# Softmax denominators of an attention block handled in two halves of four head pairs, and the first unit vectors moved behind the last sum of squares

## The chip, the cores and the metric

The kernel runs on one core of one Trainium2 chip. The metric is the device time of one execution in microseconds (us). The kernel before took 1274.05 us (median of 3 runs, 1270.75 to 1278.34). The trace shown here is of one further execution, which took 1274.77 us, 1273.0 us of them from its first to its last instruction. TensorE is called PE, VectorE DVE, ScalarE ACT, GpSimd POOL, SyncE SP. SP computes nothing here; it issues nearly all DMA transfers, in the order of its program.

## The reference

One transformer block in float32, on 32 sequences of 256 tokens with 128 features. Cut to what matters:

```python
x = tokens                                  # (32, 256, 128)
h = rmsnorm(layernorm(x)) * norm_w
q, k, v = h @ Wq, h @ Wk, h @ Wv            # 16 heads of 64
q, k = unit(q) * sq, unit(k) * sk           # each head's vector divided by its length, times a scale
sim = tanh(q @ k.T / 50) * 50 / 8
out = softmax(sim) @ v                      # exp(sim) @ v, divided by the row sums of exp(sim)
x = x + out @ Wo
x = x + ffn(layernorm(x))                   # binarized weights, 512 hidden, erf gelu
```

The row sums of exp(sim) are the denominators. Per group there are 512 query positions times 16 heads of them.

## The kernel before

A group is two sequences (512 tokens); there are 16. The 16 heads are 8 pairs of two heads. The program of each engine is written out in full, with no loops on the chip, and the engines meet through semaphores alone. Iteration g works on three groups at once: the attention of group g, the projections of group g+1 (PREP) and the end of group g-1 (FIN: output projection and feed-forward). It has 8 slots, one for each head pair. Each slot has 6 places; the table SLOTS (L43) says which job PE does at each. After place 0 of slot j come the scores of pair j (L711, `scores`), ahead of place 5 the denominators of pair j-1 (L716). The jobs: "x" transposes a normed input, "qk" and "v" are projections, "ss" the sums of squares of q and k, "pv" the product of probabilities and v, "wo" the output projection, "ta", "t2", "h", "y", "ty" the end of the block. A job takes one of three PSUM banks by its place (place modulo 3), and waits until ACT or DVE has copied out what stood there.

DVE works in the written order: behind each place it takes that job's bank, after place 0 it makes the unit vectors of the next pair (L872, `unit_vectors`; those of the next group's first pair after place 4 of slot 7), and then what the table VECTOR_WORK (L55) names for the slot and place. POOL adds the exponentials over the two key tiles (`key_sums`, L493), two instructions for each pair.

The denominators go this way. PE adds up `key_sums` of all 8 pairs into one PSUM tile, row j for pair j (L724; `start` at pair 0, `stop` at pair 7). This is complete only in slot 0 of the next iteration. DVE inverts the tile (`den_reciprocal`, L870, `rden`), SP writes the rows to DRAM (`dens_to_dram`, L379, `den_rows`) and loads them back spread over partitions (`load_dens`, L390, two buffers `dens`, each for two pairs), and DVE multiplies the outputs of two pairs at a time (`divide`, L895, steps 0 to 3). "wo" of that group, at place 3 of slot 3, waits for all four steps (L673).

The inverse lengths go a like way: "ss" to `sumsq` on DVE (L917, L919), to DRAM and back as `packed` (L347, L350), eight small DVE instructions at place 3 of slot 6 ("norms", L838 to L856), to DRAM (L356), and back spread over partitions as `norms` (`load_norms`, L370, two buffers). The load for pair j may start when the unit vectors of pair j-2 are made. All these transfers stand in one queue, SP's. At the start of the program, `first` on DVE makes the first group's unit vectors of pair 0 ahead of taking the last "ss".

Of the kernel before, what the change touches and what calls it, by code (L numbers as in the profile page):

```python
# [10 lines left out]
GROUPS = BATCH * SEQ // TOK  # L11
# [44 lines left out]
    (0, 5): ["den_reciprocal"],  # L56
    (1, 5): ["divide0"],
    (2, 1): ["divide1", "stats"],
    (2, 4): ["divide2"],
    (2, 5): ["divide3"],  # L60
    (3, 5): ["apply"],
    (5, 1): ["ln2_apply"],
    (6, 3): ["norms"],
# [117 lines left out]
def build(nc, x, wq, wkv, wo, w1, w2, vectors, sel32, out):  # L181
# [8 lines left out]
    with ExitStack() as ctx:  # L190
# [138 lines left out]
        def _(sp):  # L329
# [43 lines left out]
            def dens_to_dram(n, parity):  # L373

                sp.wait_ge(rden_ready, n + 1)
                for e in range(2):
                    for s in range(2):
                        c = 32 * (2 * e + s)
                        sp.dma_start(den_rows[parity, e, :, s, :], rden[c:c + PAIRS, :]).then_inc(dens_out, 16)  # L379

            def load_dens(n, parity, k):

                if k == 0:
                    sp.wait_ge(dens_out, n * 64 + 64)
                if k >= 2:

                    sp.wait_ge(o_divided, n * 4 + (k - 1))
                for e in range(2):
                    rows = den_rows[parity, e, 2 * k:2 * k + 2, :, :]
                    sp.dma_start(dens[k % 2][e * DH:(e + 1) * DH, :, :, :], rows.partition_broadcast(DH))\  # L390
                        .then_inc(dens_loaded[k % 2], 16)
# [15 lines left out]
            def iteration(g, b, prep, fin):  # L407
# [8 lines left out]
                if fin:  # L416
                    dens_to_dram(g - 1, 1 - b)
                    load_dens(g - 1, 1 - b, 0)
                    load_dens(g - 1, 1 - b, 1)
                load_norms(g, 4, 1 - b)  # L420
                if fin:
                    load_dens(g - 1, 1 - b, 2)
                    load_dens(g - 1, 1 - b, 3)
                for j in range(5, PAIRS):
                    load_norms(g, j, 1 - b)
# [14 lines left out]
            def last():  # L440
                dens_to_dram(GROUPS - 1, 1)
                for k in range(PAIRS // 2):
                    load_dens(GROUPS - 1, 1, k)
                taken(sp, last_job("ty", 0))
                store(GROUPS - 1)
                sp.wait_ge(stored, 16 * GROUPS)
# [171 lines left out]
        def _(pe):  # L618
# [97 lines left out]
            def denominators(g, j):  # L716
                if j == 0 and not (isinstance(g, int) and g == 0):
                    pe.wait_ge(rden_ready, g)

                pe.wait_ge(sums_ready, g * (2 * PAIRS) + (2 * j + 2))  # L720
                for s in range(2):
                    for e in range(2):
                        q = 32 * (2 * e + s)
                        mm = nc.tensor.matmul(den_ps[q:q + 32, 0:SEQ], den_sel[j], key_sums[j % 2][:, s, e, :],  # L724
                                              start=(j == 0), stop=(j == PAIRS - 1))
# [53 lines left out]
        def _(dve):  # L779
# [84 lines left out]
            def den_reciprocal(n):  # L864

                dve.wait_ge(den_done, n * PAIRS + PAIRS)
                if not (isinstance(n, int) and n == 0):

                    dve.wait_ge(dens_out, n * 64)
                nc.vector.reciprocal(rden[:, :], den_ps[:, 0:SEQ]).then_inc(rden_ready, 1)  # L870
# [79 lines left out]
            def first():  # L950
# [6 lines left out]
                for kind, i in FIRST:  # L957
# [6 lines left out]
                    if (kind, i) == ("ss", 3):  # L964
                        ln1_stats(1)
                        inverse_norms(0)
                        unit_vectors(0, 0, 0)
# [3 lines left out]
            def iteration(g, b, prep, fin):  # L971
                for j in range(PAIRS):
                    for place, part in enumerate(slot_jobs(j, prep, fin)):
# [11 lines left out]
                        for what in VECTOR_WORK.get((j, place), ()):  # L985
# [4 lines left out]
                            elif what == "den_reciprocal":  # L990
                                if fin:
                                    den_reciprocal(g - 1)
                            elif what.startswith("divide"):
                                if fin:
# [9 lines left out]
            def last():  # L1004
                take(last_job("pv", PAIRS - 1), "pv", PAIRS - 1, GROUPS - 1, 1)
                den_reciprocal(GROUPS - 1)
                for k in range(PAIRS // 2):
# [57 lines left out]
```

## Time and profile before

| | |
|---|---|
| median of 3 runs | 1274.05 us |
| profiled execution | 1274.77 us, span 1273.0 us |
| PE busy | 1164.7 us, 91% of the span |
| ACT, DVE, POOL busy | 919.6, 646.1, 444.9 us |
| granted clock of PE, mean | 0.976 of full speed |

An iteration in the middle lasts about 74 us. The iteration that the rows below are taken from has its first scores at 555.50 us and the next iteration's at 629.79 us. Busy time of PE is that of modelled, overlapping instructions; what it idles, and for whom, is read from the gaps that the trace puts ahead of an instruction.

### The profile page before, as it was taken

The numbers are of one execution on the slowest core, as the hardware profiler recorded it, in microseconds if no ns is written. First come the engines' busy times: TensorE is split into PE (matmuls) and PEld (weight loads), VectorE is DVE, ScalarE is ACT, GpSimd is POOL, SyncE is SP. The second block draws the span as 40 slices with busy tenths as digits, with TensorE's granted clock in tenths as the row PEclk, the third lists the DMA queues.
The fourth block names the chain that finished last, engine by engine and source line by source line (L and its number), as shares of the span: only waits on it lengthen the run. The fifth ranks groups of instructions, "written<-read, shape, count | busy, mean of one in ns | idle before, by whom it ended". The sixth has DMA issues, their size and how long they took to land.

```text
span 1273.0 us, 20352 instructions
## 1 busy us (share of the span) xinstructions
PE 1164.7 (91%) x7560; PEld 566.5 (44%) x7560; DVE 646.1 (51%) x936; ACT 919.6 (72%) x1251; POOL 444.9 (35%) x551
## 2 busy tenths in 40 slices
PE   5797999999999999999999999999999999997765
PEld 1344444444444444444444444444444444444432
DVE  4444564555455455455545555464555555454522
ACT  6696778886877788686778858778786777875340
POOL 0242434334252433434243332434325243333310
PEclk9898999999999999999999999999999999998887
DMA  3314426071442607143351713426062352606220
GB/s 107 100 53 103 102 65 167 24 182 48 110 102 77 155 26 189 39 123 89 86 146 41 173 37 102 112 64 167 24 164 63 98 116 65 159 24 162 55 69 24
DMA packets 81984, 121.18 MB, mean 95 GB/s; under 512 B 8768, under 2 KB 39872, under 8 KB 81888
## 3 DMA queue, kind: packets, MB, share of 16 engines
q1 hardware_dynamic: 81072, 119.09, 37.1%
q8 instruction: 62, 1.02, 0.4%
q10 hardware_dynamic: 816, 0.80, 0.2%
q14 instruction: 34, 0.28, 0.1%
HBM read 112.90 MB, written 6.95 MB: 94 GB/s over the span
## 4 chain that ended last, share of the span: by engine, by line
PE 58%; DMA 17%; DVE 12%; ACT 6%; issue 4%; SPq 2%; POOL 1%; DVEq 0%; ACTq 0%; POOLq 0%
PE score L711 13%; PE work L668 11%; PE work L648 9%; DMA dens<-den_rows 9%; PE work L629 9%; PE work L653 4%; DMA norms<-norm_rows 4%; PE work L659 3%; PE den_ps L724 3%; DVE o_sb L895 3%; DVE units L887 3%; PE work L693 2%; DMA den_rows<-rden 2%; DMA norm_rows<-rnorm 2%; ACT probs L591 2%
## 5 line engine op out<-in xcount | busy, mean ns | idle before, releaser
L493 POOL TENSOR_TENSOR key_sums<-probs 128x512 f32<-128x512 f32 x256 | 332.0, 1319 | 595.4 <-ACT probs L596 593.3
L591 ACT ACTIVATE probs<-score 128x1024 f32<-128x1024 f32 x256 | 259.7, 1029 | 124.3 <-PE score L711 124.1
L711 PE MATMUL score<-units 64*128 64x256 f32 x2048 | 263.1, 397 | 26.7 <-DVE units L887 26.7
L539 ACT ACTIVATE squares<-work 128x512 f32<-128x512 f32 x256 | 155.1, 606 | 150.3 <-PE work L648 147.5
L596 ACT ACTIVATE probs<-probs 128x1024 f32<-128x1024 f32 x256 | 258.5, 1073 | 0.2
L668 PE MATMUL work<-probs,v_sb 128*64 128x256 f32 x2048 | 249.7, 386 | 0.5 <-ACT raw L560 0.5
L711 PEld LDWEIGHTS score<-units 64*128 64x128 f32 x2048 | 191.9, 191 | 102.9 <-issue 53.4
L887 DVE TENSOR_TENSOR units<-raw,norms 128x1024 f32<-128x1024 f32 x128 | 185.5, 1449 | 42.8 <-DMA norms<-norm_rows 42.8
L921 DVE COPY o_sb<-work 128x512 f32<-128x512 f32 x128 | 88.3, 690 | 222.2 <-PE work L668 221.9
L668 PEld LDWEIGHTS work<-probs,v_sb 128*64 128x64 f32 x2048 | 135.8, 137 | 115.0 <-issue 58.7
L895 DVE TENSOR_TENSOR o_sb<-o_sb,dens 128x1024 f32<-128x1024 f32 x64 | 84.6, 1323 | 74.6 <-DMA dens<-den_rows 74.5
L629 PE MATMUL work<-o_sb,wo_sb 128*128 128x512 f32 x240 | 109.4, 610 | 11.2 <-DVE o_sb L895 10.7
L648 PE MATMUL work<-xT_hi,w_hi 128*128 128x512 f16 x256 | 99.7, 389 | 2.1 <-DVE xT_lo L907 1.7
L648 PE MATMUL work<-xT_lo,w_hi 128*128 128x512 f16 x256 | 98.3, 384 | 0.0
L648 PE MATMUL work<-xT_hi,w_lo 128*128 128x512 f16 x256 | 97.9, 383 | 0.0
L552 ACT ACTIVATE v_sb<-work 128x512 f32<-128x512 f32 x128 | 76.9, 618 | 24.8 <-PE work L653 24.7
L562 ACT ACTIVATE raw<-work,small 128x512 f32<-128x512 f32 x128 | 89.2, 697 | 0.0
L464 POOL TENSOR_TENSOR mom<-stat 128x4 f32<-128x4 f32 x32 | 16.5, 515 | 197.8 <-DVE stat L942 169.6
L724 PE MATMUL den_ps<-key_sums,consts 128*32 128x256 f32 x1024 | 81.8, 390 | 2.2 <-POOL key_sums L493 2.2
L560 ACT ACTIVATE raw<-work 128x512 f32<-128x512 f32 x128 | 77.5, 606 | 0.0
L629 PEld LDWEIGHTS work<-o_sb,wo_sb 128*128 128x128 f32 x240 | 45.6, 195 | 70.3 <-issue 70.3
L659 PE MATMUL work<-squares,consts 128*32 128x512 f32 x512 | 67.5, 598 | 6.1 <-ACT squares L539 6.0
(87 smaller groups left out, 1032.0 us busy)
## 6 DMA issues: line engine op xcount, KB each, us to landing
norms<-norm_rows SPq DMA_DIRECT2D x256, 256.0 KB, 4.9
dens<-den_rows SPq DMA_DIRECT2D x128, 256.0 KB, 4.7
x_in<-in_tokens_dram SPq DMA_DIRECT2D x16, 256.0 KB, 3.6
residual<-in_tokens_dram SPq DMA_DIRECT2D x16, 256.0 KB, 2.9
out_dram<-out_sb SPq DMA_DIRECT2D x16, 256.0 KB, 2.2
sum_rows<-sumsq SPq DMA_DIRECT2D x68, 16.0 KB
packed<-sum_rows SPq DMA_DIRECT2D x17, 64.0 KB, 1.8
norm_rows<-rnorm SPq DMA_DIRECT2D x17, 64.0 KB, 1.6
```

The lines of the kernel that those rows point to most:

```text
L493: nc.gpsimd.tensor_tensor(key_sums[b][:, s, :, :], tiles[:, :, 0, :], tiles[:, :, 1, :], ALU.add)\
L539: return nc.scalar.activation(squares[:, n % SQUARES, :], work[:, job.bank, :], ACT.Square)
L591: nc.scalar.activation(probs[j % 2][s][:, :], score[:, s, :], ACT.Tanh, scale=1.0 / SOFTCLAMP).then_inc(scores_taken, 1)
L596: nc.scalar.activation(probs[j % 2][s][:, :], probs[j % 2][s][:, :], ACT.Exp, scale=SOFTCLAMP * DH ** -0.5).then_inc(probs_ready, 1)
L629: return nc.tensor.matmul(bank, wo_sb[:, j, :], o_sb[:, o_place(j, parity), :], start=(j == 0), stop=(j == PAIRS - 1))
L648: mm = nc.tensor.matmul(bank, w[:, col:col + P], xt[:, :], start=(s == 0), stop=(s == 2))
L659: mm = nc.tensor.matmul(bank[32 * c:32 * c + 32, :], sum_sel[i], squares[:, rank(4 * i + c, group) % SQUARES, :], start=True, stop=True)
L668: mm = nc.tensor.matmul(bank[e * DH:(e + 1) * DH, s * SEQ:(s + 1) * SEQ], v_sb[parity][:, s * KT + kt, (2 * i + e) * DH:(2 * i + e + 1) * DH],
L711: mm = nc.tensor.matmul(score[:, s, c:c + SEQ], keys, units[j % 2][own, 0, s * SEQ:(s + 1) * SEQ], start=True, stop=True)
L724: mm = nc.tensor.matmul(den_ps[q:q + 32, 0:SEQ], den_sel[j], key_sums[j % 2][:, s, e, :], start=(j == 0), stop=(j == PAIRS - 1))
L887: nc.vector.tensor_tensor(units[j % 2][:, :, :], raw[:, t:t + 2, :], norms[j % 2][:, :, :], ALU.mult)\
L895: nc.vector.tensor_tensor(o, o, dens[k % 2][:, :, :, :], ALU.mult).then_inc(o_divided, 1)
```

## The change

PE's denominators now make two sums of four pairs each (`start` at pairs 0 and 4, `stop` at 3 and 7), in the same PSUM tile. Each half is inverted by a reciprocal of the whole tile, its four rows of each block are written to DRAM, and two loads of `dens` follow. The half of pairs 0 to 3 is inverted in slot 4 of its own iteration, and divided in slots 5 and 6. The half of pairs 4 to 7 is inverted in slot 0 of the next iteration, as all were before, and divided in slots 1 and 2. PE waits for the first half's reciprocal ahead of the denominators of pair 4. In `first`, the unit vectors of pair 0 now stand behind the last "ss".

```diff
 VECTOR_WORK = {
-    (0, 5): ["den_reciprocal"],
-    (1, 5): ["divide0"],
+    (0, 5): ["reciprocal1"],
+    (1, 5): ["divide2"],
...
-            def dens_to_dram(n, parity):
+            def dens_to_dram(n, parity, half):
-                sp.wait_ge(rden_ready, n + 1)
+                sp.wait_ge(rden_ready, n * 2 + half + 1)
                 for e in range(2):
                     for s in range(2):
-                        c = 32 * (2 * e + s)
-                        sp.dma_start(den_rows[parity, e, :, s, :], rden[c:c + PAIRS, :]).then_inc(dens_out, 16)
+                        c = 32 * (2 * e + s) + 4 * half
+                        sp.dma_start(den_rows[parity, e, 4 * half:4 * half + 4, s, :], rden[c:c + 4, :])\
+                            .then_inc(dens_out, 16)
             def load_dens(n, parity, k):
-                if k == 0:
-                    sp.wait_ge(dens_out, n * 64 + 64)
-                if k >= 2:
-                    sp.wait_ge(o_divided, n * 4 + (k - 1))
+                if k % 2 == 0:
+                    sp.wait_ge(dens_out, n * 128 + (k // 2 + 1) * 64)
+                if n or k >= 2:
+                    sp.wait_ge(o_divided, n * 4 + k - 1)
...
                 if fin:
-                    dens_to_dram(g - 1, 1 - b)
-                    load_dens(g - 1, 1 - b, 0)
-                    load_dens(g - 1, 1 - b, 1)
-                load_norms(g, 4, 1 - b)
-                if fin:
+                    dens_to_dram(g - 1, 1 - b, 1)
                     load_dens(g - 1, 1 - b, 2)
                     load_dens(g - 1, 1 - b, 3)
-                for j in range(5, PAIRS):
-                    load_norms(g, j, 1 - b)
+                load_norms(g, 4, 1 - b)
+                load_norms(g, 5, 1 - b)
+                load_norms(g, 6, 1 - b)
+                dens_to_dram(g, b, 0)
+                load_dens(g, b, 0)
+                load_dens(g, b, 1)
+                load_norms(g, 7, 1 - b)
...
             def denominators(g, j):
                 if j == 0 and not (isinstance(g, int) and g == 0):
-                    pe.wait_ge(rden_ready, g)
+                    pe.wait_ge(rden_ready, g * 2)
+                if j == PAIRS // 2:
+                    pe.wait_ge(rden_ready, g * 2 + 1)
...
-                                              start=(j == 0), stop=(j == PAIRS - 1))
+                                              start=(j % (PAIRS // 2) == 0), stop=(j % (PAIRS // 2) == PAIRS // 2 - 1))
...
-            def den_reciprocal(n):
-                dve.wait_ge(den_done, n * PAIRS + PAIRS)
+            def den_reciprocal(n, half):
+                dve.wait_ge(den_done, n * PAIRS + (half + 1) * PAIRS // 2)
...
                     if (kind, i) == ("ss", 3):
                         ln1_stats(1)
                         inverse_norms(0)
-                        unit_vectors(0, 0, 0)
+                unit_vectors(0, 0, 0)
                 signs_out()
```

The order of PE, ACT and POOL stays; that of DVE and SP moves. DVE in slots 1 to 3 of an iteration, from the first `sumsq` (L917, later L923) to the unit vectors ahead of "wo", before (L895 is `divide`):

```order
L917 TENSOR_SCALAR sumsq<-work 128x512
L895 TENSOR_TENSOR o_sb<-o_sb,dens 128x1024
L887 TENSOR_TENSOR units<-raw,norms 128x1024
L895 TENSOR_TENSOR o_sb<-o_sb,dens 128x1024
L824 BN_STATS stat<-x_in 128x6 x4
L921 COPY o_sb<-work 128x512
L895 TENSOR_TENSOR o_sb<-o_sb,dens 128x1024
L919 SCALAR_TENSOR_TENSOR sumsq<-work,sumsq 128x512
L895 TENSOR_TENSOR o_sb<-o_sb,dens 128x1024
L887 TENSOR_TENSOR units<-raw,norms 128x1024
```

The same stretch of DVE now (L901 is `divide`):

```order
L923 TENSOR_SCALAR sumsq<-work 128x512
L901 TENSOR_TENSOR o_sb<-o_sb,dens 128x1024
L893 TENSOR_TENSOR units<-raw,norms 128x1024
L901 TENSOR_TENSOR o_sb<-o_sb,dens 128x1024
L830 BN_STATS stat<-x_in 128x6 x4
L927 COPY o_sb<-work 128x512
L925 SCALAR_TENSOR_TENSOR sumsq<-work,sumsq 128x512
L893 TENSOR_TENSOR units<-raw,norms 128x1024
```

Two of the four divisions have left; the second `sumsq` and the unit vectors no longer stand behind one. DVE in slots 5 and 6, from the transposed "t2" (x2T) to the start of the inverse lengths ("norms", rnorm), before:

```order
L905 CAST x2T_hi<-work 128x512
L907 TENSOR_TENSOR x2T_lo<-work,x2T_hi 128x512
L887 TENSOR_TENSOR units<-raw,norms 128x1024
L921 COPY o_sb<-work 128x512
L838 TENSOR_SCALAR rnorm<-packed 128x128
L846 SCALAR_TENSOR_TENSOR newton<-rnorm 128x128
```

The same stretch of DVE now, from the reciprocal of the first half (L876) on:

```order
L876 RECIPROCAL rden<-den_ps 128x256
L925 SCALAR_TENSOR_TENSOR sumsq<-work,sumsq 128x512
L893 TENSOR_TENSOR units<-raw,norms 128x1024
L953 TENSOR_SCALAR residual<-x,mom,rstd 128x128 x4
L927 COPY o_sb<-work 128x512
L925 SCALAR_TENSOR_TENSOR sumsq<-work,sumsq 128x512
L911 CAST x2T_hi<-work 128x512
L913 TENSOR_TENSOR x2T_lo<-work,x2T_hi 128x512
L901 TENSOR_TENSOR o_sb<-o_sb,dens 128x1024
L893 TENSOR_TENSOR units<-raw,norms 128x1024
L927 COPY o_sb<-work 128x512
L901 TENSOR_TENSOR o_sb<-o_sb,dens 128x1024
```

One division now stands ahead of the unit vectors of pair 7, one between the take of "pv" 5 (L927) and the inverse lengths, which follow. SP from the write of the denominators to the write of the sums of squares, before:

```order
L379 DMA den_rows<-rden 8x256 x4
L390 DMA dens0<-den_rows 64x1024 x2
L390 DMA dens1<-den_rows 64x1024 x2
L370 DMA norms0<-norm_rows 64x2x512 x2
L390 DMA dens0<-den_rows 64x1024 x2
L390 DMA dens1<-den_rows 64x1024 x2
L370 DMA norms1<-norm_rows 64x2x512 x2
L370 DMA norms0<-norm_rows 64x2x512 x2
L370 DMA norms1<-norm_rows 64x2x512 x2
L347 DMA sum_rows<-sumsq 8x512 x4
```

The same stretch of SP now:

```order
L380 DMA den_rows<-rden 4x256 x4
L392 DMA dens0<-den_rows 64x1024 x2
L392 DMA dens1<-den_rows 64x1024 x2
L371 DMA norms0<-norm_rows 64x2x512 x2
L371 DMA norms1<-norm_rows 64x2x512 x2
L371 DMA norms0<-norm_rows 64x2x512 x2
L380 DMA den_rows<-rden 4x256 x4
L392 DMA dens0<-den_rows 64x1024 x2
L392 DMA dens1<-den_rows 64x1024 x2
L371 DMA norms1<-norm_rows 64x2x512 x2
L348 DMA sum_rows<-sumsq 8x512 x4
```

Four writes and four loads now stand ahead of the last load of `norms`, that for pair 7, and of the sums.

## Rows read from the trace of the kernel before

**Rows 1.** Groups by line and shape: count, busy, mean ns, idle before and its releasers.

```profile
L629 PE MATMUL work<-o_sb,wo_sb 128*128 128x512 f32 x240 | 109.4, 610 | 11.2 <-DVE o_sb L895 10.7
...
L653 PE MATMUL work<-w_hi,xT_hi 128*128 128x512 f16 x128 | 50.1, 391 | 11.7 <-DVE sumsq L919 8.6 <-ACT raw L560 1.5 <-ACT raw L562 0.6
...
L870 DVE RECIPROCAL rden<-den_ps 128x256 f32<-128x256 f32 x16 | 28.1, 1757 | 9.1 <-PE den_ps L724 9.1
```

**Rows 2.** Timeline of PE, one iteration: start, us, line, tiles, [idle before <-releaser].

```profile
584.38 7.10 PE L629 MATMUL work<-o_sb,wo_sb 128*128 128x512 f32 x16 [0.45 <-DVE o_sb L895]
...
600.40 0.64 PE L724 MATMUL den_ps<-key_sums,consts 128*32 128x256 f32 x8
...
616.99 0.39 PE L687 MATMUL work<-x2T_hi,sgn1T 128*128 128x512 f16 x1
...
629.79 2.00 PE L711 MATMUL score<-units 64*128 64x256 f32 x16 [0.83 <-DVE units L887]
```

**Rows 3.** Timeline of DVE, the same iteration.

```profile
611.69 1.55 DVE L887 TENSOR_TENSOR units<-raw,norms 128x1024 f32<-128x1024 f32 x1
615.57 0.69 DVE L921 COPY o_sb<-work 128x512 f32<-128x512 f32 x1 [2.33 <-PE work L668]
...
620.32 0.29 DVE L856 SCALAR_TENSOR_TENSOR rnorm<-newton,rnorm 128x128 f32<-128x128 f32 x1
...
627.66 2.07 DVE L887 TENSOR_TENSOR units<-raw,norms 128x1024 f32<-128x1024 f32 x1
```

**Rows 4.** Timeline of POOL, the same iteration.

```profile
609.66 2.50 POOL L493 TENSOR_TENSOR key_sums<-probs 128x512 f32<-128x512 f32 x2 [5.11 <-ACT probs L596]
616.28 2.55 POOL L493 TENSOR_TENSOR key_sums<-probs 128x512 f32<-128x512 f32 x2 [4.12 <-ACT probs L596]
```

**Rows 5.** Timeline of SP's issues, the same iteration.

```profile
567.93 2.39 SPq L390 DMA_DIRECT2D dens<-den_rows  x4
570.37 1.25 SPq L370 DMA_DIRECT2D norms<-norm_rows  x2
```

**Rows 6.** Tile norms, 570 to 572 us: the two loads issued behind four of dens.

```profile
DMA to landing us min/median/max: 6.0/6.2/6.5
```

**Rows 7.** DMA from 251 to 254.6 us: queue packets, MB, share; issues, median us to landing.

```profile
q8 instruction: 1, 0.02, 2.3%
...
norm_rows<-rnorm SPq DMA_DIRECT2D x1, 64.0 KB, 3.3
```

**Rows 8.** DMA from 620.4 to 622.3 us: the same write, in the iteration of rows 2.

```profile
norm_rows<-rnorm SPq DMA_DIRECT2D x1, 64.0 KB, 1.5
```

**Rows 9.** DMA from 608 to 610 us.

```profile
q8 instruction: 1, 0.02, 3.6%
```

**Rows 10.** Timeline of PE, at the start and at the end of iteration 0.

```profile
43.17 0.61 PE L653 MATMUL work<-w_hi,xT_hi 128*128 128x512 f16 x1 [4.66 <-DVE sumsq L919]
...
111.16 3.78 PE L711 MATMUL score<-units 64*128 64x256 f32 x16 [6.77 <-DVE units L887]
```

**Rows 11.** Timeline of PE: "wo" in iteration 9 and in the last iteration.

```profile
734.15 8.58 PE L629 MATMUL work<-o_sb,wo_sb 128*128 128x512 f32 x16 [0.76 <-DVE o_sb L895]
...
1181.47 8.49 PE L629 MATMUL work<-o_sb,wo_sb 128*128 128x512 f32 x16 [4.65 <-DVE o_sb L895]
```

**Rows 12.** Timeline of PE, the last group's "wo".

```profile
1237.47 7.78 PE L629 MATMUL score<-o_sb,wo_sb 128*128 128x512 f32 x12 [10.30 <-DVE o_sb L895]
1245.74 1.98 PE L629 MATMUL score<-o_sb,wo_sb 128*128 128x512 f32 x4 [0.48 <-DVE o_sb L895]
```

**Rows 13.** Timelines of DVE and of SP at the last group's division.

```profile
1236.10 1.22 DVE L895 TENSOR_TENSOR o_sb<-o_sb,dens 128x1024 f32<-128x1024 f32 x1 [7.10 <-DMA dens<-den_rows]
1238.49 1.23 DVE L895 TENSOR_TENSOR o_sb<-o_sb,dens 128x1024 f32<-128x1024 f32 x1 [1.16 <-DMA dens<-den_rows]
...
1229.04 1.30 SPq L379 DMA_DIRECT2D den_rows<-rden  x4
1231.36 9.47 SPq L390 DMA_DIRECT2D dens<-den_rows  x8
```

More of the change, by code:

```diff
@@ L55 @@
 VECTOR_WORK = {
-    (0, 5): ["den_reciprocal"],
-    (1, 5): ["divide0"],
-    (2, 1): ["divide1", "stats"],
-    (2, 4): ["divide2"],
-    (2, 5): ["divide3"],
+    (0, 5): ["reciprocal1"],
+    (1, 5): ["divide2"],
+    (2, 1): ["divide3", "stats"],
     (3, 5): ["apply"],
+    (4, 5): ["reciprocal0"],
     (5, 1): ["ln2_apply"],
+    (5, 5): ["divide0"],
+    (6, 2): ["divide1"],
     (6, 3): ["norms"],
@@ L440, in last @@
             def last():
-                dens_to_dram(GROUPS - 1, 1)
-                for k in range(PAIRS // 2):
-                    load_dens(GROUPS - 1, 1, k)
+                dens_to_dram(GROUPS - 1, 1, 1)
+                load_dens(GROUPS - 1, 1, 2)
+                load_dens(GROUPS - 1, 1, 3)
                 taken(sp, last_job("ty", 0))
@@ L862, in inverse_norms @@
                     norm_newton(r, step)
-            def den_reciprocal(n):
-                dve.wait_ge(den_done, n * PAIRS + PAIRS)
-                if not (isinstance(n, int) and n == 0):
-                    dve.wait_ge(dens_out, n * 64)
+            def den_reciprocal(n, half):
+                dve.wait_ge(den_done, n * PAIRS + (half + 1) * PAIRS // 2)
+                if n or half:
+                    dve.wait_ge(dens_out, n * 128 + half * 64)
                 nc.vector.reciprocal(rden[:, :], den_ps[:, 0:SEQ]).then_inc(rden_ready, 1)
@@ L989, in iteration @@
                                     ln2_apply(g - 1)
-                            elif what == "den_reciprocal":
-                                if fin:
-                                    den_reciprocal(g - 1)
-                            elif what.startswith("divide"):
-                                if fin:
+                            elif what.startswith("reciprocal"):
+                                if step == 0:
+                                    den_reciprocal(g, 0)
+                                elif fin:
+                                    den_reciprocal(g - 1, 1)
+                            elif what.startswith("divide"):
+                                if step < 2:
+                                    taken(dve, job_of(g, "pv", 2 * step, prep, fin))
+                                    taken(dve, job_of(g, "pv", 2 * step + 1, prep, fin))
+                                    divide(g, b, step)
+                                elif fin:
                                     if step == 3:
@@ L1005, in last @@
                 take(last_job("pv", PAIRS - 1), "pv", PAIRS - 1, GROUPS - 1, 1)
-                den_reciprocal(GROUPS - 1)
-                for k in range(PAIRS // 2):
+                den_reciprocal(GROUPS - 1, 1)
+                for k in range(2, PAIRS // 2):
                     if k == PAIRS // 2 - 1:
```

## The prediction

> **What bounds the kernel now.** I read the waits of PE first, then PE's timeline over one iteration, then the timelines of DVE, POOL and SP over the same stretch, then the two ends of the program. In the middle PE runs almost without a gap: over the 74 us of the iteration shown it waits 0.45 us at "wo" for the divisions and 0.83 us at the next group's first scores for unit vectors [rows 2], and about as little at the few other places. So a shorter chain of denominators can give back only what PE waits for it, and a longer chain of something else shows at once where its cover is thin. The grouped lines price the first: over the whole run "wo" waited 10.7 us for divisions, and "v" 8.6 us for a `sumsq` on DVE [rows 1], which in slot 2 stands behind a division that waits for its load.
>
> The sum is made against the profiled execution, 1274.77 us, which lies 0.7 us above the median of the runs, 1274.05.
>
> **Waits that go in iterations 1 to 14.** Of the 10.7 us, 4.65 belong to the last iteration [rows 11]; of the 8.6 us, 4.66 to the start [rows 10]. What is left is 6.05 + 3.94 = 10.0 us. The two divisions that stay in slots 1 and 2 are served by the first round of loads (issued at 567.93 here, [rows 5]) as the first two were; the second round, which ended last, is gone, and "wo" has some 7 us to spare. In one iteration the waits also slowed PE: "wo" took 8.58 us there [rows 11] against 7.10 [rows 2]. That is 1.5 more. Together -11.5.
>
> **The last iteration.** PE has no projections there and runs into the chain: 4.65 us of wait, then a "wo" of 8.49 us [rows 11]. The wait goes whole, since both divisions that remain come ahead of it. The length falls to between 8.49 and 7.10; PE will have just worked, so I take 1.3 off. Together -5.95.
>
> **The end.** For the last group, writing the rows out begins at 1229.04 and the loads at 1231.36; the first two divisions come at 1236.10 and 1238.49, the other two wait for a second round [rows 13], and "wo" ends at 1245.74 + 1.98 = 1247.72 [rows 12]. Now half of "wo" can run while the rows travel, and the two divisions left fall on 1236.10 and 1238.49. Eight of the 16 instructions are then left: four from 1237.47, four from 1239.8. At the 0.65 us of the first twelve (7.78 / 12) they end near 1242.7, at the speed of the last four at 1241.8, and at twice that time near 1245.4. So the gain is 2.3 to 5.9; PE will have idled ahead of them as it did ahead of the twelve, so I take -4.5.
>
> **The start.** The 4.66 us of wait [rows 10] go, as "ss" is taken at once. But the transposes and scores behind need DVE's work that follows the same unit vectors, and these come no sooner. PE then idles later instead. Bounds: -4.66, and +1.8 if the scores then run as after the idling at 111.16 (3.78 us against 2.00, [rows 2, 10]). I take 0.
>
> **What is added on DVE.** 16 more reciprocals of 1.757 us [rows 1], 28 us. The first half's sum is complete at 600.40 + 0.64 [rows 2], so its reciprocal ends near 602.9, where DVE would otherwise wait for "ss". PE needs it only a slot later. I cost it at 0; without that cover it is 1.8 us an iteration. PE's added wait has only the projections and scores of slot 5 behind it, and is met long before. SP's 64 more writes (1.30 us for four, [rows 13]) fall where SP waits anyway.
>
> **The load for pair 7, now behind four loads.** From 602.9 it takes 2.32 us to the first load of `dens` (1231.36 - 1229.04, [rows 13]): 605.2. Four issues take 2.39 [rows 5], then come the two of `norms`, until 608.9. Issued like this behind four of `dens`, such a pair landed 6.0 to 6.5 us after issue [rows 6]: some 614.7. The unit vectors of pair 7, so far at 611.69 [rows 3], come then and end near 616.0. The take of "pv" 5 (0.69, [rows 3]) follows and ends at 616.7. PE's "h" at 616.99 [rows 2] needs that bank. It fits, by 0.3 us. It doesn't fit where something delays the load. Such a thing is in the trace: where a packet of the instruction queue lay in the same stretch, the write of `norm_rows` took 3.3 us to land [rows 7], else 1.5 [rows 8]. Between the places that answer to 605 and 614 us of this iteration I find such a packet in 5 of 14 iterations; this is one [rows 9]. A delay of 1.8 costs PE 1.5; unit vectors that slip past 616.28 meet POOL's two `key_sums` [rows 4] and end some 2.4 us later than PE can bear. I take 1.6 in each of the 5: +8. The bounds are 0 and 14 times 2.4 = +34.
>
> **The inverse lengths, now behind a division.** They end at 620.32 + 0.29 [rows 3]. A division of 1.23 us [rows 13] now comes ahead, and it begins within POOL's 616.28 to 618.83 [rows 4]. Unit vectors that began at 611.69, beside POOL's pair of 609.66, took 1.55 us [rows 3, 4]. If the division isn't held, the chain is 0.6 us late, since the small instructions then run clear of POOL; if it is held and POOL's second instruction too, up to 1.8. Here the unit vectors at 627.66 last 2.07 [rows 3], I take it for the same reason; started later they would last about 1.2, as a division does, and so end 0 to 1 us later. Where the write of `norm_rows` already lands late behind an instruction packet (6 of 14), it now comes after that packet, and little is lost. I take 0.2 each, +2.5; the bounds are 0 and 14 times 1.8 = +25. In iteration 0 the whole of it shows, since PE waits there for this chain already (6.77, [rows 10]): +1.5, between 0.6 and 1.8.
>
> The Trainium skill has a rule on this meeting: "SBUF — State Buffer", section "SBUF: two separate sides", says that VectorE with two SBUF inputs and GpSimd share a pair of ports as an exclusive lock, held for a whole instruction. By it both new divisions can be held up, and hold up POOL in turn. The 1.55 us beside POOL's pair agrees [rows 3, 4]. Without it the term of the inverse lengths would be about 0 and the sum some 2.5 us lower.
>
> **Sum.** -11.5 - 5.95 - 4.5 + 0 + 8 + 2.5 + 1.5 = -9.95; 1274.77 - 9.95 = 1264.8. So I forecast 1265 us.
>
> **Rivals.**
> 1. The load for pair 7 always arrives in time. For it: it fits on paper. Then the 8 us fall away: 1257.
> 2. The boundary becomes the bound. `packed` and `norms` come late in every iteration, through POOL's instructions and through the sums, which are now written behind six loads; the first scores wait some 1.1 us more each time: 15.4 in place of 2.5 gives 1278. For it: the wait at 629.79 is there already [rows 2]. Against it: the 2.07 us have room [rows 3].
> 3. Slower: the load for pair 7 is late in every iteration. It decides from a landing later than about 615.0 in the time of rows 2; past 616.28 POOL's pair makes it 2.4 us in each of 14 iterations, 34 in place of 8: 1290. For it: the 0.3 us of room rests on a landing measured once. Against it: SP's queue was quiet in that stretch before.
>
> **How the numbers follow.** My case 0.48, rival 1 0.17, rival 2 0.18, rival 3 0.17. A measurement here can tell about 0.5% from no change, which is 6.4 us: faster means below 1267.7. My own case spans 1259 to 1272 and lies below that with 0.36 of its 0.48, above it with 0.12; with rival 1 that makes 0.52 faster (0.01 of it lost to the first). Rival 2 gives 0.14 to "same" and 0.04 to "slower", so same 0.26 and slower 0.22. The range leaves out the far part of rival 3 and a little below rival 1: 1254 to 1283. My case is the likeliest, so its time is the prediction.
>
> **What would show it.** Right: no wait at "wo" or "v" for divisions or `sumsq` in iterations 1 to 15; the last "wo" split in two, ending some 4 to 5 us sooner after its reciprocal; the start about as late as before; waits of 1 to 2.5 us at "h" in slot 6 in some iterations only. Wrong: a wait at "h" in nearly every iteration (rival 3), none at all (rival 1), or first scores that wait 2 us and more each time (rival 2).

## The result, and the profile after

The changed kernel takes 1266.47 us (median of 20 runs, 1260.79 to 1274.39), the kernel before beside it 1273.28 us. The ratio is 0.9942, with a 95% interval of 0.9929 to 0.9954. The forecast was 1265 us. The profiled execution of the changed kernel took 1265.63 us (span 1263.8), 9.14 less than that of before.

The total was met by luck, as errors of opposite sign made each other good: the halves give more than was forecast, the inverse lengths take more, and the load for pair 7 costs almost nothing. The numbers of the lines move by a few; "wo" of the groups is L632 now, the first scores L714, the unit vectors L893, the divisions L901, the guess of the inverse lengths L844.

The groups by line on the page of the kernel after (count | busy us, mean ns | idle before, its releasers):

```profile
L714 PE MATMUL score<-units 64*128 64x256 f32 x2048 | 270.6, 406 | 32.4 <-DVE units L893 32.2
...
L893 DVE TENSOR_TENSOR units<-raw,norms 128x1024 f32<-128x1024 f32 x128 | 176.5, 1379 | 73.3 <-DMA norms<-norm_rows 72.6
...
L632 PE MATMUL work<-o_sb,wo_sb 128*128 128x512 f32 x240 | 106.0, 594 | 0.0
```

"wo" waits no more, where it waited 10.7 us for divisions, and its mean falls from 610 to 594 ns [rows 1]. The waits for a `sumsq` are gone from the list of PE's waits as well. In exchange PE waits 32.2 us at scores for unit vectors; before it was 26.7.

Where the time went, in the two profiled executions. A stretch between two starts of a group's first scores is one iteration; an iteration in which nothing is late takes 72.85 us (the commonest period of the kernel of the first experiment below). Each iteration's excess over that was put down to the places where its instructions on PE fall behind that pattern.

| Term of the sum | forecast us | measured us |
|---|---|---|
| waits at "wo" and "v" in iterations 1 to 14 | -11.5 | -15.7 |
| last iteration | -5.95 | -6.3 |
| the end | -4.5 | -4.3 |
| the start | 0 | +0.6 |
| the load for pair 7 | +8 | +0.1 |
| inverse lengths behind a division, iterations 1 to 14 | +2.5 | +13.8 |
| the same in iteration 0 | +1.5 | +3.1 |
| sum | -9.95 | -8.7 (the two executions differ by 9.14) |

The first scores of groups 1 and 15 lie 1042.61 us apart before and 1039.89 after, 2.7 less; the three rows on iterations 1 to 14 sum to -1.8. The other 0.9 is not placed.

The last iteration is the time from the first scores of group 15 to the reciprocal of the end: 73.49 us before (1153.77 to 1227.26), 67.20 after (1154.77 to 1221.97). The end is from that reciprocal to the end of the last "wo": 20.46 us before, 16.18 after. On PE and DVE of the kernel after:

```profile
1177.87 7.59 PE L632 MATMUL work<-o_sb,wo_sb 128*128 128x512 f32 x16
...
1221.82 3.70 PE L632 MATMUL score<-o_sb,wo_sb 128*128 128x512 f32 x8
1232.11 6.04 PE L632 MATMUL score<-o_sb,wo_sb 128*128 128x512 f32 x8 [6.59 <-DVE o_sb L901]
```

```profile
1221.97 1.75 DVE L876 RECIPROCAL rden<-den_ps 128x256 f32<-128x256 f32 x1
1230.83 1.23 DVE L901 TENSOR_TENSOR o_sb<-o_sb,dens 128x1024 f32<-128x1024 f32 x1 [7.11 <-DMA dens<-den_rows]
1233.05 1.22 DVE L901 TENSOR_TENSOR o_sb<-o_sb,dens 128x1024 f32<-128x1024 f32 x1 [1.00 <-DMA dens<-den_rows]
```

The wait of 4.65 us ahead of "wo" [rows 11] is gone. Half of the last "wo" runs at 1221.82, beside the reciprocal and the rows' travel, and only eight instructions are left behind the divisions, where 16 stood [rows 12, 13]. They take 6.04 us at a granted clock of 0.61, after PE had idled for 6.59; the eight before that idling took 3.70 at 1.00.

The other half of the story lies around one boundary. DVE of the kernel after, in the iteration whose sums begin to be written at 691.88:

```profile
696.35 1.22 DVE L893 TENSOR_TENSOR units<-raw,norms 128x1024 f32<-128x1024 f32 x1 [1.30 <-DMA norms<-norm_rows]
697.50 0.68 DVE L927 COPY o_sb<-work 128x512 f32<-128x512 f32 x1
698.10 1.22 DVE L901 TENSOR_TENSOR o_sb<-o_sb,dens 128x1024 f32<-128x1024 f32 x1
699.23 1.29 DVE L844 TENSOR_SCALAR rnorm<-packed 128x128 int32<-128x128 int32 x1
700.55 1.26 DVE L852 SCALAR_TENSOR_TENSOR newton<-rnorm 128x128 f32<-128x128 f32 x1
...
703.48 0.29 DVE L862 SCALAR_TENSOR_TENSOR rnorm<-newton,rnorm 128x128 f32<-128x128 f32 x1
...
710.52 1.23 DVE L893 TENSOR_TENSOR units<-raw,norms 128x1024 f32<-128x1024 f32 x1 [0.97 <-DMA norms<-norm_rows]
```

POOL at the same place:

```profile
698.08 3.58 POOL L496 TENSOR_TENSOR key_sums<-probs 128x512 f32<-128x512 f32 x2 [4.12 <-ACT probs L599]
```

The unit vectors of pair 7 wait 1.30 us for their load and still let the take of "pv" 5 come in time. The division then stands where the guess stood. POOL's pair, which starts with it, takes 3.58 us in place of 2.55 [rows 4], and the guess and the step behind it still take 1.29 and 1.26 us. The inverse lengths end at 703.77, that is 11.89 us behind the writing of the sums; before it was 10.54 in 14 of 14 iterations (620.61 - 610.07 in the iteration of [rows 3]). The unit vectors of the next group now wait for the load that hangs on them. What that does on PE, at the boundary of group 5 and at "h" in slot 6 of iteration 9:

```profile
408.57 0.60 PE L646 MATMUL work<-consts,x_in 128*128 128x128 f32 x4
410.80 3.68 PE L714 MATMUL score<-units 64*128 64x256 f32 x16 [1.63 <-DVE units L893]
...
772.66 0.39 PE L690 MATMUL work<-x2T_hi,sgn1T 128*128 128x512 f16 x1 [0.73 <-DVE o_sb L927]
```

The second wait, 0.73 us at "h", is the only one there for the take of "pv" 5 in the whole run. It puts "h" back by 0.80 us against the pattern, and by the end of the slot PE has made up 0.67 of that. The first wait is at one of five boundaries, among groups 2 to 15, where the scores took 3.5 to 3.8 us in place of 2.00. The table of the stretches of that boundary (busy time of PE, PEld, DVE, ACT, POOL; granted clock; DMA share; GB/s) says why:

```profile
403.00:410.80 7.80, 5.74 (x30) 2.48 (x27) 2.78 (x4) 4.13 (x5) 2.49 (x2) 1.00 0.54 143
410.80:414.50 3.70, 3.70 (x17) 2.63 (x18) 2.97 (x4) 1.02 (x1) 0.00 (x0) 0.54 0.24 71
414.50:420.00 5.50, 5.50 (x38) 2.34 (x39) 1.54 (x2) 4.73 (x7) 0.58 (x1) 1.00 0.91 245
```

The granted clock is 1.00 ahead of the scores and behind them, and 0.54 while they run: nearly all of that stretch is at 1.2 GHz, the lower of the two levels, after PE had idled 0.43 us and then 1.63 us. So a wait at this place has two prices. The waits at the first scores of groups 2 to 15 sum to 21.6 us where they were 15.4 before, +6.2; and four of the starts within iterations 1 to 14 lose another 1.6 us each at half the clock, one of them 2.8 with what runs behind the scores, +7.6 in all. Before, only the start of iteration 1 and that of the last iteration were so slow.

### The profile page after: what moved, and what is told of

Same layout as the page of the kernel before. It is cut to its first block, busy times and chain, and to the rows that moved or that the text cites. A ratio compares the mean times of both kernels' runs of the same rounds, so it can differ in the third digit from the quotient of the medians.

```text
span 1263.8 us, 20527 instructions
## 1 busy us (share of the span) xinstructions
PE 1166.2 (92%) x7560; PEld 572.4 (45%) x7560; DVE 670.0 (53%) x952; ACT 919.0 (73%) x1251; POOL 440.6 (35%) x551
## 4 chain that ended last, share of the span: by engine, by line
PE 61%; DMA 17%; DVE 13%; SPq 5%; issue 2%; ACT 1%; POOL 0%; DVEq 0%; ACTq 0%; POOLq 0%
PE score L714 14%; PE work L671 12%; PE work L651 12%; DMA norms<-norm_rows 12%; PE work L632 8%; PE work L656 5%; PE den_ps L730 4%; PE work L662 3%; DVE units L893 3%; DMA norm_rows<-rnorm 2%; SPq L392 2%; DVE rden L876 2%; DVE o_sb L901 2%; DMA den_rows<-rden 2%; DVE rnorm L844 1%
## 5 line engine op out<-in xcount | busy, mean ns | idle before, releaser
L496 POOL TENSOR_TENSOR key_sums<-probs 128x512 f32<-128x512 f32 x256 | 358.5, 1422 | 604.6 <-ACT probs L599 603.4
L714 PE MATMUL score<-units 64*128 64x256 f32 x2048 | 270.6, 406 | 32.4 <-DVE units L893 32.2
L714 PEld LDWEIGHTS score<-units 64*128 64x128 f32 x2048 | 196.5, 195 | 110.4 <-issue 52.6
L893 DVE TENSOR_TENSOR units<-raw,norms 128x1024 f32<-128x1024 f32 x128 | 176.5, 1379 | 73.3 <-DMA norms<-norm_rows 72.6
L927 DVE COPY o_sb<-work 128x512 f32<-128x512 f32 x128 | 88.2, 689 | 172.3 <-PE work L671 172.1
L632 PE MATMUL work<-o_sb,wo_sb 128*128 128x512 f32 x240 | 106.0, 594 | 0.0
L901 DVE TENSOR_TENSOR o_sb<-o_sb,dens 128x1024 f32<-128x1024 f32 x64 | 92.8, 1450 | 23.9 <-DMA dens<-den_rows 23.4
L929 DVE COPY turning<-work 128x512 f32<-128x512 f32 x15 | 10.4, 692 | 135.6 <-PE work L632 135.6
L467 POOL TENSOR_TENSOR mom<-stat 128x4 f32<-128x4 f32 x32 | 6.5, 204 | 183.3 <-DVE stat L948 154.5
```

The source lines that it names most:

```text
L496: nc.gpsimd.tensor_tensor(key_sums[b][:, s, :, :], tiles[:, :, 0, :], tiles[:, :, 1, :], ALU.add)\
L632: return nc.tensor.matmul(bank, wo_sb[:, j, :], o_sb[:, o_place(j, parity), :], start=(j == 0), stop=(j == PAIRS - 1))
L714: mm = nc.tensor.matmul(score[:, s, c:c + SEQ], keys, units[j % 2][own, 0, s * SEQ:(s + 1) * SEQ], start=True, stop=True)
L893: nc.vector.tensor_tensor(units[j % 2][:, :, :], raw[:, t:t + 2, :], norms[j % 2][:, :, :], ALU.mult)\
L901: nc.vector.tensor_tensor(o, o, dens[k % 2][:, :, :, :], ALU.mult).then_inc(o_divided, 1)
```

## The experiments

The first question was what the 13.8 us at the boundary come from. Two things stand ahead of the inverse lengths after the change: the division on DVE (A), and on SP six loads ahead of the sums, so that `packed` is issued 4.7 to 6.6 us after the writing of the sums begins, where it was 2.45 in most iterations before (B). Theory A and theory B below mean these two.

**The division behind the inverse lengths.**

```
-    (6, 2): ["divide1"],
-    (6, 3): ["norms"],
+    (6, 3): ["norms", "divide1"],
```

> The second division of slot 6 stands behind the inverse lengths, everything else as after. Theory A (the division ahead of the inverse lengths costs the boundary): the inverse lengths end again about 10.55 us after the writing of the sums begins (before 10.54, after 11.77 to 12.79), although `packed` is still issued 4.7 to 5.4 us after that beginning (before 2.45); the waits at the first scores of groups 2 to 15 fall from 21.6 us to about 15, fewer of these scores take 3.7 us, and the kernel takes 1255 to 1261 us. Theory B (the sums written behind six loads make `packed` late, and this holds the inverse lengths): they still end at 11.2 or later, the waits stay above 19 us, and the time stays at 1264 to 1268.

Measured: 1251.17 us (1247.31 to 1253.0), ratio to before 0.9818 (0.9789 to 0.9847). DVE of this kernel:

```profile
539.32 0.68 DVE L926 COPY o_sb<-work 128x512 f32<-128x512 f32 x1
539.92 0.96 DVE L843 TENSOR_SCALAR rnorm<-packed 128x128 int32<-128x128 int32 x1
540.91 1.25 DVE L851 SCALAR_TENSOR_TENSOR newton<-rnorm 128x128 f32<-128x128 f32 x1
...
543.83 0.29 DVE L861 SCALAR_TENSOR_TENSOR rnorm<-newton,rnorm 128x128 f32<-128x128 f32 x1
544.04 1.22 DVE L900 TENSOR_TENSOR o_sb<-o_sb,dens 128x1024 f32<-128x1024 f32 x1
```

The sums begin to be written at 533.32 here, so the inverse lengths end at 10.80, while `packed` is issued as late as before this edit (4.64). The division follows in a place where DVE idles. The waits at the first scores fall to 15.9 us, and of the starts of groups 1 to 15 only that of group 1 is at half the clock. Theory A holds. The gain over the changed kernel, 15.3 us, is larger than the 5 to 11 expected: in the two traces 5.7 us are waits, 7.6 the half clock at the four starts, and iteration 0 ends 2.5 us sooner.

**The loads behind the sums, both divisions behind the inverse lengths.**

```
                 dens_to_dram(g, b, 0)
-                load_dens(g, b, 0)
-                load_dens(g, b, 1)
                 load_norms(g, 7, 1 - b)
                 if prep:
                     pack_sums(...)
+                load_dens(g, b, 0)
+                load_dens(g, b, 1)
+                if prep:
                     norms_to_dram(g + 2, b)
...
-    (5, 5): ["divide0"],
-    (6, 2): ["divide1"],
-    (6, 3): ["norms"],
+    (6, 3): ["norms", "divide0", "divide1"],
```

> On SP the load for pair 7 and the sums come ahead of the two loads of `dens`; both divisions stand behind the inverse lengths. Takes away the division and the loads ahead of the sums at once. `packed` is issued 2.45 us after the writing of the sums begins, as before; the unit vectors of pair 7 wait for no load; the inverse lengths end at about 10.55. Theory A: little more than with the division alone moved, 1253 to 1261 us. Theory B: all of the gain appears here and not there, about 1255 to 1260.

Measured: 1252.49 us (1246.31 to 1253.55), 0.9827 (0.98 to 0.9855). `packed` is issued at 2.44 to 3.2 and the inverse lengths end at 10.53 in 14 of 14 iterations. Against the first experiment that is 0.27 us sooner, and no gain in time. So the loads ahead of the sums cost nothing that these runs can tell once the division is out of the way.

**Loads out of the way, other work in the division's place.** To the last kernel:

```
-    (3, 5): ["apply"],
+    (6, 2): ["apply"],
     (6, 3): ["norms", "divide0", "divide1"],
```

> As the kernel with the loads behind the sums, but the four small instructions of the first norm's application (1.11 us, x_in) are moved from slot 3 to the place ahead of the inverse lengths where the division stood: the loads are out of the way, the DVE work ahead stays. Theory A: the inverse lengths end at 11.5 to 11.9 again, the first scores wait as after the change (about 21 us in all), 1262 to 1267 us. Theory B: they end at about 10.55, and the time is that of the kernel with the loads behind the sums within 2 us.

Measured: 1257.59 us (1255.94 to 1263.88), 0.9881 (0.9853 to 0.9908). DVE of this kernel, with the writing of the sums at 841.75:

```profile
847.85 3.03 DVE L834 TENSOR_SCALAR x_in<-x_in,mom,rms 128x128 f32<-128x128 f32 x4
850.81 0.22 DVE L843 TENSOR_SCALAR rnorm<-packed 128x128 int32<-128x128 int32 x1
...
853.01 0.29 DVE L861 SCALAR_TENSOR_TENSOR rnorm<-newton,rnorm 128x128 f32<-128x128 f32 x1
```

The inverse lengths end at 11.55 as theory A says, with `packed` long there. The four instructions take 3.03 us here, beside POOL's pair, and 1.11 elsewhere. The time is 5 us above the kernel with the loads behind the sums, where I expected 10 or more, and below the range of theory A: the mechanism is confirmed, its size was expected too large. The kernel is 9 us below the changed one, where the end lies between 11.77 and 12.76, since in five iterations the load for pair 7 pushes the division and the guess further back. That is a cost of the loads; how much of the 9 us it makes is not shown.

**The front move undone.**

```
                         inverse_norms(0)
-                unit_vectors(0, 0, 0)
+                        unit_vectors(0, 0, 0)
```

> Only the move of the first unit vectors is undone: they stand behind the first inverse lengths again, ahead of the last sum of squares. The prediction put this part of the change at 0: 1264 to 1269 us, within 2 us of the changed kernel, PE waiting about 4.7 us at `v` again and so much less at the transposes that follow. Rival: the move is worth up to the 4.66 us of wait that it took away, then 1270 to 1272 here; or it costs up to 1.8, then 1264.

Measured: 1265.99 us (1260.82 to 1268.86), 0.9932 (0.9914 to 0.995): no difference to the changed kernel. PE of this kernel, and of the changed one, at the same place:

```profile
42.99 0.61 PE L656 MATMUL work<-w_hi,xT_hi 128*128 128x512 f16 x1 [4.88 <-DVE sumsq L925]
51.69 0.39 PE L656 MATMUL work<-w_hi,xT_hi 128*128 128x512 f16 x1 [0.62 <-ACT raw L565]
```

```profile
45.59 1.08 PE L646 MATMUL work<-consts,x_in 128*128 128x128 f32 x4 [5.21 <-DVE x_in L835]
51.79 0.39 PE L656 MATMUL work<-w_hi,xT_hi 128*128 128x512 f16 x1 [0.62 <-ACT raw L565]
```

The wait only moves, from "v" to the transposes, and 51.7 is reached either way. The 0.6 in the table above is a difference of the two executions, not of the move.

**The last "wo" in one piece.**

```
-                            if j % 2 == 0:
-                                pe.wait_ge(o_divided, (GROUPS - 1) * 4 + (j // 2 + 1))
+                            if j == 0:
+                                pe.wait_ge(o_divided, (GROUPS - 1) * 4 + PAIRS // 2)
```

> As after, but the last output projection waits for all four divisions of the last group before its first instruction. Theory A (the gain at the end comes from the half of that projection that runs while the rows of the second half travel): the 16 instructions run after 1234.3 in one piece, at the 9.8 us that the kernel before shows for them (7.78 for 12 and 1.98 for four), and end near 1244 in place of 1238.15: 5 to 8 us slower than the changed kernel, about 1272 us. Theory B (it comes from the second round of loads that is gone, and the order on PE hardly counts): 0 to 2 us slower.

Measured: 1268.98 us (1263.69 to 1278.41), 0.9951 (0.9922 to 0.9979). PE of this kernel:

```profile
1240.70 9.97 PE L632 MATMUL score<-o_sb,wo_sb 128*128 128x512 f32 x16 [12.66 <-DVE o_sb L901]
```

From the last wait at scores to the end of "wo" it is 70.5 us (1180.19 to 1250.67) against 64.0 after the change (1174.15 to 1238.15): 6.5 longer in the trace, as theory A says. The medians differ by 2.5 only, the two ratios by 0.0009, about 1 us, which lies in the range of theory B, and their intervals overlap. The trace shows the mechanism; that the runs pay 6.5 for it is not shown.

**Two divisions ahead.**

```
-    (5, 5): ["divide0"],
-    (6, 2): ["divide1"],
+    (6, 2): ["divide0", "divide1"],
```

> As after, but the first division of the group too stands ahead of the inverse lengths: two divisions there in place of one, the loads unchanged. Theory A (the price is DVE's time ahead of the inverse lengths): they end another 1.2 us later, at 13.0 or more behind the writing of the sums; the first scores wait 1 to 1.3 us more in each of 14 groups, and more of them run at half the clock for 3.7 us in place of 2.0: 1282 to 1300 us. Theory B (the loads ahead of the sums): no change, 1264 to 1269 us.

Measured: 1288.89 us (1286.65 to 1292.17), slower than before: 1.012 (1.0087 to 1.0152). DVE, with the writing of the sums at 852.67:

```profile
858.78 3.42 DVE L900 TENSOR_TENSOR o_sb<-o_sb,dens 128x1024 f32<-128x1024 f32 x2
862.13 1.28 DVE L843 TENSOR_SCALAR rnorm<-packed 128x128 int32<-128x128 int32 x1
...
865.40 0.29 DVE L861 SCALAR_TENSOR_TENSOR rnorm<-newton,rnorm 128x128 f32<-128x128 f32 x1
```

The lengths end at 13.02. With a second division the loss doubles and more: 22.4 us over the changed kernel. The kernels with halves stand in one order, but for the first two, which are alike: lengths that end at 10.53 and 10.80 give 1252.5 and 1251.2 us, at 11.55 1257.6, at 11.94 (mean of the changed kernel) 1266.5, at 13.0 and more 1288.9. From the fourth to the fifth, the first scores of groups 2 to 15 come 0.87 us later each (21.27 against 20.40 behind the writing of the sums), 12 us; iteration 0 adds 1.5, and nine of these 14 starts are at half the clock, where it was five.

**The inverse lengths earlier.** Now the question was what is left at the boundary. To the kernel with the loads behind the sums:

```
+    (6, 1): ["guess"],
     (6, 3): ["norms", "divide0", "divide1"],
...
+                            elif prep and what == "guess":
+                                norm_guess(g + 2)
+                                for s in range(5):
+                                    norm_newton(g + 2, s)
                             elif prep:
-                                inverse_norms(g + 2)
+                                for s in range(5, NEWTON_STEPS - 1):
+                                    norm_newton(g + 2, s)
```

"guess" now makes the guess and five of the seven steps ahead of the take of "pv" 5, "norms" the last two.

> As the kernel with the loads behind the sums, but the guess and five of the seven steps of the inverse lengths stand ahead of the take of pv 5 in slot 6, where DVE idles, and the last two behind it. The question is whether the boundary is what is left: there the first scores waited 0.83 to 1.85 us in each of 14 groups. Theory A (the chain through the inverse lengths sets the first scores): it ends 1.0 to 1.3 us sooner, at about 9.3 us behind the writing of the sums; first scores wait 0 to 0.3 us where `norm_rows` lands in 1.56 us and under 1 us where it takes 3.4; 1237 to 1244 us. Rival (the take of pv 5, now behind six small instructions, holds `h`, or POOL's `key_sums` holds the last steps as long as before): `h` waits 0.4 us or more in every iteration and the first scores as before, 1252 to 1260 us.

Measured: 1251.16 us (1248.07 to 1252.46), 0.9818 (0.9789 to 0.9847). Neither came: the lengths end at 8.91, 1.6 us sooner, `h` waits as little as before in all iterations but two (2.63 and 3.55 us), and yet the first scores wait 0.83 us in nearly every group. The chain through the inverse lengths does not set them. DVE and POOL of this kernel at the boundary:

```profile
619.50 0.81 DVE L935 TENSOR_SCALAR turning<-work,small 128x512 f32<-128x512 f32 x1 [2.93 <-PE work L696]
620.23 2.07 DVE L893 TENSOR_TENSOR units<-raw,norms 128x1024 f32<-128x1024 f32 x1
```

```profile
618.72 2.50 POOL L496 TENSOR_TENSOR key_sums<-probs 128x512 f32<-128x512 f32 x2 [7.31 <-ACT probs L599]
```

The unit vectors wait for no load; they take 2.07 us and end at 622.30, 1.08 us behind POOL's pair (621.22). They did so in the kernel before, too [rows 3].

**POOL's pair behind the unit vectors.** To this kernel, and to that of the first experiment:

```
                 for j in range(PAIRS):
+                    if j == 0 and not (isinstance(g, int) and g == 0):
+                        pool.wait_ge(units_ready, g * PAIRS + 1)
                     if not (isinstance(g, int) and g == 0 and j == 0):
                         sums(g * PAIRS + (j - 1), (j - 1) % 2)
```

> As the kernel with the lengths earlier, but POOL's key sums of the last pair of a group wait until the unit vectors of the next group's first pair are done (the sum of them is wanted some 10 us later). There the inverse lengths came sooner and the first scores still waited 0.83 us in 12 of 14 groups, behind unit vectors of 2.07 us beside POOL's 2.50 us. Theory A (those unit vectors are held by POOL's instruction): they take 1.23 us and the first scores wait 0 to 0.1 us, some 0.8 us less in 14 groups: 1238 to 1243 us. Rival (they are late by their place behind the take of `y`, whatever POOL does): still 2 us or a wait of 0.6 to 0.8, 1249 to 1253 us.

> As the kernel with the second division behind the inverse lengths, with the same wait on POOL. There the loads for the unit vectors land about where these begin (0.23 us of wait in one group). Theory A: the unit vectors take 1.23 us, the first scores wait 0.1 to 0.5 us where `norm_rows` lands in 1.56 us and as before where it takes longer: 1243 to 1248 us. Rival: no change, 1250 to 1253 us.

Measured: 1233.7 us (1230.54 to 1244.35), 0.9719 (0.9678 to 0.976), and 1244.87 us (1240.0 to 1248.94), 0.9788 (0.9758 to 0.9818). Both fall as theory A says, the first by a few us more. In the kernel it is compared with, two iterations of the profiled execution were 2 and 5 us longer than the others, where `packed` came late, which is part of the difference. DVE and POOL of the first:

```profile
615.32 0.81 DVE L937 TENSOR_SCALAR turning<-work,small 128x512 f32<-128x512 f32 x1 [2.93 <-PE work L698]
616.05 1.22 DVE L895 TENSOR_TENSOR units<-raw,norms 128x1024 f32<-128x1024 f32 x1
```

```profile
617.34 2.50 POOL L496 TENSOR_TENSOR key_sums<-probs 128x512 f32<-128x512 f32 x2 [10.03 <-DVE units L895]
```

The unit vectors take 1.22 us, and the first scores of groups 2 to 14 wait for nothing; an iteration takes 72.00 us. This is the fastest kernel of the study, 2.8% under the kernel before. Without the earlier lengths, in the other one, six boundaries still wait 0.2 to 0.5 us, and three wait 1.6 to 1.8, where the write of `norm_rows` took 2.9 to 3.2 us to land.

**What the halves are worth by themselves.** The same two edits on the kernel before, with its one sum of eight pairs:

> The kernel before, with its one sum of eight pairs, and the two later edits alone: five steps of the inverse lengths ahead of the take of pv 5, POOL's pair behind the unit vectors. Against the same edits on the halves (1233.7 us) it prices the halves where the boundary takes nothing back. Theory A (the terms of the prediction as they stood): waits in iterations 1 to 14 11.5, last iteration 5.95, end 4.5, so 22 us slower: 1254 to 1257 us. Theory B (the waits at `wo` and `v` cost PE about 15.7 in these iterations, some 0.2 us more at each place than is shown as waiting): 26 us slower, 1258 to 1262 us. Theory C (a boundary that waits less lets the chain of denominators catch up, or makes it later): under 18 us or over 30 us slower.

Measured: 1261.44 us (1257.58 to 1263.84), 0.9913 (0.9891 to 0.9935). The halves are worth 27.7 us here between the medians, and 24.7 by the two ratios; the 26 of theory B lie between. PE's group of "wo" in this kernel, and its place in the last iteration:

```profile
L632 PE MATMUL work<-o_sb,wo_sb 128*128 128x512 f32 x240 | 108.8, 607 | 11.7 <-DVE o_sb L898 11.3
```

```profile
1170.17 9.36 PE L632 MATMUL work<-o_sb,wo_sb 128*128 128x512 f32 x16 [4.65 <-DVE o_sb L898]
```

The waits that the halves remove are all back. In the two traces, iterations 1 to 14 differ by 20.6 us (1031.87 against 1011.28). About 17 of it are "wo" and "v", where theory A has 11.5. Two waits at `h` (1.33 and 3.31 us) and scores at half the clock behind the second add 5, where the guess, now ahead of the take of "pv" 5, itself waited for a late `packed`; the kernel with the halves has some 3 us of delays of its own in this stretch.

## Why the prediction was right, and where it was not

- *Waits that go in iterations 1 to 14*: they went, all of them. The size was too small: -15.7 against -11.5. A wait that is shown as 0.45 us puts PE's later instructions back by 0.61, one of 0.29 by 0.45, and "wo" came 0.29 late in some iterations where no wait is shown at all. I summed the idle time that the profile lists; the time between the starts around it is what counts.
- *The last iteration* (-5.95 against -6.3) and *the end* (-4.5 against -4.3) held in mechanism and size.
- *The start* at 0: held, and shown by undoing it.
- *What is added on DVE*, 16 reciprocals at 0: no wait on PE answers to them.
- *The load for pair 7* at +8: missed, it is +0.1. The unit vectors of pair 7 begin 4.0 to 5.0 us behind the writing of the sums in 13 of 14 iterations; the forecast's 614.7 is 4.6. The take of "pv" 5 then begins at 5.5 to 6.1, and PE at "h" bears that. The step that failed is "I take 1.6 in each of the 5": in iterations 6 to 10 an instruction packet lay in the stretch of the load, 2.8 to 3.4 us behind the start of the writing, and the load was late in one of them (the unit vectors at 5.84, the wait of 0.73 above). Of this term alone, rival 1 was right.
- *The inverse lengths, now behind a division* at +2.5: the step that failed by most. The bounds of 0.6 to 1.8 for the chain held in 13 of 14 iterations: the lengths end 1.2 to 1.5 us later, and 2.2 where the load for pair 7 was late. The lower bound let the small instructions run clear of POOL; in the iteration shown they did not, since the division held POOL's pair back (3.58 us) and the pair then held two of them. Two choices behind the bounds were wrong. The first was that the unit vectors, held by POOL until then, would end only a little later: a load that lands after POOL's pair is over makes them wait for itself, and the first scores come 0.44 us later on average (6.2 / 14), not 0.2, most where the write of `norm_rows` also lands late. I had taken it that such a write now comes behind the packet; it landed in 1.8 to 2.9 us in six of 14 iterations. (Before, it took 2.4 to 3.6 in seven of 14, not in six as the prediction counted.) The second is the clock: 7.6 us of half-speed scores, of which the forecast has nothing, though [rows 10] show what PE does after idling (3.78 us). Waits and clock together bring this term near the 15.4 that rival 2 named, but only in part in its way: first scores waited 2 us and more at three of 14 boundaries, not each time, and the late sums that it counts on cost nothing that the second experiment can tell. That the total held is luck: -4.2 and -7.9 in two terms stand against +11.3 and +1.6 in two others.
- *Iteration 0* at +1.5: it was +3.1. The transposes there wait 3.27 us for a take on DVE that the held chain delays, and the unit vectors of the next group come later by that.

The Trainium skill, "SBUF — State Buffer", section "SBUF: two separate sides", says that a VectorE instruction with two SBUF inputs, or in a mode that uses both ports, and a GpSimd instruction that reads SBUF lock each other out of a shared pair of ports for a whole instruction. The traces agree: the same unit vectors took 2.07 us beside POOL's pair and 1.22 when POOL was made to wait, POOL's pair took 3.58 beside the division, and the guess, with one input, took 1.29 in place of 0.22. In the prediction I applied the rule to the new divisions, and gave the 2.07 us the same reason, but did not ask what the wait of 0.83 us at the boundary would be without it.

What stays open: why the clock fell at some boundaries and not at others. The scores took 3.68 us behind a wait of 1.63 and, in the kernel with the division moved, 2.00 us behind one of 1.71; the stretch of that one, in the same columns as above:

```profile
407.30:411.00 3.70, 3.65 (x25) 2.18 (x27) 3.00 (x4) 1.83 (x3) 0.00 (x0) 1.00 0.24 71
```

The Trainium skill, "TensorE: Matmul & The Clock Gate", section "Part 1: The HAM clock gate (the "warmup" mystery)", says that the count of slow matmuls varies between runs of one kernel. The runs agree in so far as the mean granted clock goes with the time of an execution: in the changed kernel it was 0.966 in those of 1273.91 and 1274.39 us, and 0.977 and 0.976 in those of 1260.79 and 1261.56. Which of their boundaries were slow is not on record.

## What to carry to other kernels

When a chain is split, look at what the moved pieces now stand ahead of: a division of 1.2 us, harmless for its own readers, cost 15 us because it stood ahead of a chain that could not end later without a loss, and was free one place further on. Price a wait by when the next instructions start, not by the idle time listed, and add what PE loses at half the clock behind it. Before shortening the chain that a wait is put down to, look at what the instruction it waits for is itself held by: here the inverse lengths came 1.6 us sooner for nothing, until POOL's pair was moved out of the way.

## What the runs showed of the hardware

- Behind a wait of 1.3 to 3.3 us PE ran the 16 score matmuls in 3.3 to 3.8 us at some boundaries of groups 2 to 15, in 2.5 and 2.9 at two, and in 2.00 at others; behind the usual wait of 0.83 it took 2.00 each time.
- Writes of 16 KB (`sum_rows`) issued behind six broadcast loads of 256 KB landed later: the read that waits for them was issued 2 to 4 us later (`packed` at 4.7 to 6.6 in place of 2.45, and at 2.44 to 3.2 with four of the loads put behind them); the loads themselves landed 4.6 and 5.1 us after their issue (medians of `dens` and `norms`).
- Four instructions of DVE that take 1.11 us by themselves (128x128 each) took 3.03 us beside POOL's pair.
